# Layer 0 of a two-layer block: weight preparation moved into the layer's own engine programs, x loaded first, and the context's division moved behind the row maxima

## What was changed

There is no weight preparation block any more. Layer 0's own programs hold the work: SyncE asks first for batch 0's part of x and the identity, then for the four attention weights one by one, W2, the Hadamard matrix and the mask, the up weights in two parts, and last for the rest of x. The splits of the weights stand between the steps of batch 0's normalisation and projections on ScalarE, VectorE and GpSimd. Batch 0's q and k projections write to PSUM banks of their own (`psP`) in place of one shared bank. Batch 0's q and k are restacked in two halves of twelve transfers each; heads 0 to 7 wait for the first half alone. The stacked buffers of the two parities are separate, the second pair in the place of raw weights. Independently of that, in step 3 of each batch, VectorE's division of the previous batch's context (`normalise`) stands directly behind the row maxima; before, it stood behind the next batch's low part of x (`x_lo`).

```diff
--- before.py
+++ after.py
@@ -64,8 +64,11 @@
     xlo = sb("xlo", [P, 2, 2, S], F32R)
     ch = [sb("qch", [P, 2, 2, S], F32R), sb("kch", [P, 2, 2, S], F32R)]
     chi, clo = [c[:, 0] for c in ch], [c[:, 1] for c in ch]
-    qst = sb("qst", [P, 2, 2, 8, S], F32R)
-    kst = sb("kst", [P, 2, 8, S], F32R)
+    with ExitStack() as only_at_first:
+        raw_up = only_at_first.enter_context(nc.sbuf_tensor("raw_up", [P, 4, 1024], F32))
+        raw_dn = only_at_first.enter_context(nc.sbuf_tensor("raw_dn", [P, 8, 256], F32))
+    qst1, kst1 = sb("qst1", [P, 2, 8, S], F32R), sb("kst1", [P, 8, S], F32R)
+    qst, kst = [sb("qst0", [P, 2, 8, S], F32R), qst1], [sb("kst0", [P, 8, S], F32R), kst1]
     val = sb("val", [P, 2, 512])
     negmax = sb("negmax", [P, NH, 2])
     den = sb("den", [P, 2, 2, NH])
@@ -111,6 +114,24 @@
     zeroed = sem("zeroed")
     wait_done = t["wait_done"]
+
+    raw = sb("raw_qkvo", [P, 4, 2, 256])
+    fold = [sb("fold0", [P, 8, 256]), raw_dn]
+    had = sb("had", [P, P])
+    psW = [psC, psT[0], psT[1], psF]
+    psP = [psG, psS[0], psM]
+    x0_in, x_in, dn_in, had_in = (sem(n) for n in ("x0_and_ident_in", "x_in", "dn_in", "had_and_mask_in"))
+    qkvo_in, up_in = [sem(n) for n in ("wq_in", "wk_in", "wv_in", "wo_in")], [sem("up_in0"), sem("up_in1")]
+    whi_ok, wlo_ok, wlo_pool_ok = (sem(n) for n in ("weights_hi_by_act", "weights_lo_by_dve", "weights_lo_by_pool"))
+    HI = {"q": 1, "k": 2, "v": 3, "o": 4, "up0": 5, "up1": 6, "dn": 7}
+    LO_DVE = {"q": 1, "k": 2, "up0": 3, "dn": 4}
+    LO_POOL = {"v": 1, "o": 2, "up1": 3}
+    folded, rotated, half_stacked, half_ok = (sem(n) for n in ("folded", "rotated", "half_stacked", "neg_half_ok"))
+    is_first = lambda b: isinstance(b.n, int) and b.n == 0
+    flat = lambda z: z.rearrange("p c n -> p (c n)")
+    columns = lambda z: slice(512 * z, 512 * (z + 1))
+    up_part = lambda name, z: w[name][:].rearrange("p k c n -> p (k c) n")[:, :, columns(z)]
+
     def drive(eng, prepare, step):
@@ -160,24 +181,36 @@
             wait(sp, scores_ok, used)
             sp.sem_inc(wait_done, 1)
             if isinstance(a.n, int) and a.n < 2:
-                sp.wait_ge(zeroed, 2)
+                sp.wait_ge(zeroed, 2 * a.n + 2)
             def to_scratch(i):
                 sp.wait_ge(plo_ok[i], done)
                 sp.dma_start(qk_dram[a.par, i].rearrange("a m p s -> p (a m) s"), ch[i][:].rearrange("p a m s -> p (a m) s").bitcast(F32)).then_inc(stored[i][a.par], 16)
-            at_first = isinstance(a.n, int) and a.n == 0
-            if at_first:
+            def by_halves():
                 to_scratch(0)
                 to_scratch(1)
+                for m in range(2):
+                    for i, dst in enumerate((qst, kst)):
+                        if m == 0:
+                            sp.wait_ge(stored[i][a.par], in_scratch)
+                        for r in range(2):
+                            for c, part in enumerate(((0, 0, 1), (0, 1, 0))[i]):
+                                src = qk_dram[a.par, i, part, m].rearrange("(j r d) s -> r d j s", r=2, d=16)[r]
+                                row = 64 * r + 16 * c
+                                to = dst[a.par][row:row + 16, r, 4 * m:4 * m + 4] if i == 0 else dst[a.par][row:row + 16, 4 * m:4 * m + 4]
+                                sp.dma_start(to.bitcast(F32), src).then_inc(half_stacked if m == 0 else stacked[a.par], 16)
+
+            if is_first(a):
+                by_halves()
+                return
             for i, dst in enumerate((qst, kst)):
-                if not at_first:
-                    to_scratch(i)
+                to_scratch(i)
                 sp.wait_ge(stored[i][a.par], in_scratch)
                 for r in range(2):
                     for c, part in enumerate(((0, 0, 1), (0, 1, 0))[i]):
                         src = qk_dram[a.par, i, part].rearrange("m (j r d) s -> r d (m j) s", r=2, d=16)[r]
                         row = 64 * r + 16 * c
-                        to = dst[row:row + 16, a.par, r] if i == 0 else dst[row:row + 16, a.par]
+                        to = dst[a.par][row:row + 16, r] if i == 0 else dst[a.par][row:row + 16]
                         sp.dma_start(to.bitcast(F32), src).then_inc(stacked[a.par], 16)
         def store_x2(b):
@@ -193,7 +226,21 @@
             if before is not None and h == 10:
                 store_x2(before)
-        drive(sp, restack, step)
+        def prepare(a):
+            tiles = lambda z: z.rearrange("(i p) d -> p i d", p=P)
+            sp.dma_start(x2[:, 0:2], tiles(args["x"])[:, 0:2]).then_inc(x0_in, 16)
+            sp.dma_start(t["ident"][:], args["ident"]).then_inc(x0_in, 16)
+            for i in range(4):
+                sp.dma_start(raw[:, i], args["qkvoT"][i].rearrange("(c p) n -> p c n", p=P)).then_inc(qkvo_in[i], 16)
+            sp.dma_start(raw_dn[:], args["W2T"].rearrange("(c p) d -> p c d", p=P)).then_inc(dn_in, 16)
+            sp.dma_start(had[:], args["hadamard"]).then_inc(had_in, 16)
+            sp.dma_start(t["mask"][:], args["mask"]).then_inc(had_in, 16)
+            for z in range(2):
+                sp.dma_start(raw_up[:, :, columns(z)], args["upT"].rearrange("a (c p) n -> p (a c) n", p=P)[:, :, columns(z)]).then_inc(up_in[z], 16)
+            sp.dma_start(x2[:, 2:16], tiles(args["x"])[:, 2:16]).then_inc(x_in, 16)
+            restack(a)
+
+        drive(sp, prepare, step)
         sp.wait_ge(stacked[0], 192 * (NB // 2))
         sp.wait_ge(stacked[1], 192 * (NB // 2))
@@ -204,23 +251,32 @@
         def x_turn(a):
             pe.wait_ge(xn_ok, 2 * a.n + 2)
             wait(pe, val_ok, a.n)
+            if is_first(a):
+                pe.wait_ge(x0_in, 32)
             for c in range(2):
                 for i in range(2):
                     m = pe.transpose(psM[:, c * S + i * P:c * S + (i + 1) * P], xn[:, i, c * P:(c + 1) * P], t["ident"][:])
             m.then_inc(xT_ok, 1)
         def proj_qk(a, i):
-            pe.wait_ge(xlo_ok if i == 0 else plo_ok[0], a.n + 1)
+            if is_first(a):
+                pe.wait_ge(xlo_ok, 1)
+                pe.wait_ge(wlo_ok, LO_DVE["qk"[i]])
+            else:
+                pe.wait_ge(xlo_ok if i == 0 else plo_ok[0], a.n + 1)
+            out = psP[i] if is_first(a) else psM
             for m in range(2):
                 for c in range(2):
                     wc = (slice(None), i, c, slice(m * P, (m + 1) * P))
-                    last = split3(mm, psM[:, m * S:(m + 1) * S], w["hi"][wc], w["lo"][wc],
+                    last = split3(mm, out[:, m * S:(m + 1) * S], w["hi"][wc], w["lo"][wc],
                                   xhi[:, a.par, c], xlo[:, a.par, c], c == 0, c == 1)
             last.then_inc(proj_ok[i], 1)
         def proj_v(a, before):
             if before is not None:
                 pe.wait_ge(sg_ok, before.n + 1)
+            elif is_first(a):
+                pe.wait_ge(wlo_pool_ok, LO_POOL["v"])
             else:
                 pe.wait_ge(plo_ok[1], a.n + 1)
             for m in range(2):
@@ -231,11 +287,16 @@
         def scores(b, h):
             wait(pe, max_ok, 16 * b.n + h - 1)
-            if h == 0:
+            if is_first(b):
+                if h == 0:
+                    pe.wait_ge(half_stacked, 192)
+                if h == 8:
+                    pe.wait_ge(stacked[b.par], 192)
+            elif h == 0:
                 pe.wait_ge(stacked[b.par], 192 * b.uses)
             out, r, j = psS[h % 2], h % 2, (h // 8) * 4 + (h % 8) // 2
-            mm(out[:, 0:P], qst[:, b.par, r, j, 0:P], kst[:, b.par, j, 0:P], start=True, stop=True, skip_group_check=True)
-            mm(out[:, P:3 * P], qst[:, b.par, r, j, P:2 * P], kst[:, b.par, j, 0:2 * P], start=False, stop=True, skip_group_check=True).then_inc(scores_ok, 1)
+            mm(out[:, 0:P], qst[b.par][:, r, j, 0:P], kst[b.par][:, j, 0:P], start=True, stop=True, skip_group_check=True)
+            mm(out[:, P:3 * P], qst[b.par][:, r, j, P:2 * P], kst[b.par][:, j, 0:2 * P], start=False, stop=True, skip_group_check=True).then_inc(scores_ok, 1)
         def e_turn(b, h):
             pe.wait_ge(exp_ok, 16 * b.n + h + 1)
@@ -257,6 +318,10 @@
         def up(b, j):
             wait(pe, hid_ok, 8 * b.n + j)
+            if is_first(b) and j == 0:
+                pe.wait_ge(wlo_ok, LO_DVE["up0"])
+            if is_first(b) and j == 4:
+                pe.wait_ge(wlo_pool_ok, LO_POOL["up1"])
             for k in range(2):
                 for c in range(2):
                     wc = (slice(None), k, c, slice(j * P, (j + 1) * P))
@@ -300,6 +365,11 @@
             proj_qk(a, 0)
             proj_qk(a, 1)
             proj_v(a, None)
+            pe.wait_ge(folded, 6)
+            pe.wait_ge(had_in, 32)
+            for i in range(4):
+                mm(psW[i][:], had[:], flat(fold[0][:, 2 * i:2 * i + 2]), start=True, stop=True).then_inc(rotated, 1)
+            pe.wait_ge(wlo_ok, LO_DVE["dn"] + 3)
         def step(h, b, a, before):
```

(98 more changed lines are left out.)

## The computation

```
xn = layernorm(x)
q, k, v = xn @ Wq.T, xn @ Wk.T, xn @ Wv.T          # 16 heads of 16 channels
s  = softmax(causal(q @ k.T / 4)) @ v @ Wo.T
g  = silu(fwht(silu(xn @ W1.T) * (xn @ W3.T)) @ W2.T)   # fwht over 1024 hidden channels
x  = x + s * g
```

## The kernel as it stood

| | us |
|---|---|
| time, median of 3 runs | 1364.52 (1363.86 to 1365.32) |
| the profiled execution: its own time | 1362.77 |
| the profiled execution: its span | 1361.0 |
| TensorE matmul busy | 1217.3 (89%) |
| VectorE busy | 946.7 (70%) |
| ScalarE busy | 689.4 (51%) |
| GpSimd busy | 496.1 (36%) |

### One profiled run, no edit

The page is one execution under the profiler, slowest core; times in us unless marked ns, Lnnn a source line. Parts: engine busy times, 40 slices in busy tenths (PEclk is TensorE's granted clock), DMA queues, the critical chain, the costliest instruction groups (busy, mean ns, idle before and its releaser), DMA issues. The chain is left out here.

```text
span 1361.0 us, 28146 instructions
## 1 busy us (share of the span) xinstructions
PE 1217.3 (89%) x8562; PEld 1117.9 (82%) x8563; DVE 946.7 (70%) x2480; ACT 689.4 (51%) x2065; POOL 496.1 (36%) x466
## 2 busy tenths in 40 slices
PE   1499999999994698999999969999999999999994
PEld 0399999999993476999999858888888888888884
DVE  4245554555454786966666658888888888888888
ACT  2166756666672365444444335555555555555554
POOL 4111111111112234766666333334343343433432
PEclk8799999999996798999999989999999999999998
DMA  5544235413405701655555841111111111111112
GB/s 193 78 79 71 49 56 85 81 38 53 85 9 186 301 1 56 180 169 170 169 169 169 134 151 47 47 48 47 46 46 46 46 46 46 46 46 46 31 31 70
DMA packets 80952, 118.05 MB, mean 87 GB/s; under 512 B 10736, under 2 KB 64624, under 8 KB 80880
## 3 DMA queue, kind: packets, MB, share of 16 engines
q1 hardware_dynamic: 64992, 77.39, 21.2%
q0 software_dynamic: 13824, 37.77, 11.2%
q10 hardware_dynamic: 2064, 2.10, 0.4%
HBM read 81.56 MB, written 35.65 MB: 86 GB/s over the span
## 5 line engine op out<-in xcount | busy, mean ns | idle before, releaser
L1357 POOL DMA_INDIRECT yg<-y_scratch,slots x128 | 133.4, 1042 | 320.6 <-DVE mix L1525 206.2
L1458 ACT ACTIVATE e<-psS,negmax 128x256 f32<-128x256 f32 x256 | 118.3, 474 | 234.4 <-DVE negmax L1534 234.3
L1140 POOL DMA_INDIRECT xg<-xn_scratch,ids x160 | 155.0, 969 | 96.2 <-PE psXr L1152 77.4
L1161 PE MATMUL psGr<-xT,wgu 128*128 128x128 f32 x1280 | 171.5, 277 | 2.2 <-ACT xT L1181 1.4
L1161 PEld LDWEIGHTS psGr<-xT,wgu 128*128 128x128 f32 x1280 | 157.0, 193 | 3.9 <-ACT xT L1181 1.6
L536 POOL TENSOR_TENSOR hlo<-hid,hhi 128x256 fp32r<-128x256 f32 x64 | 47.1, 736 | 277.8 <-ACT hhi L367 277.8
L1534 DVE TENSOR_REDUCE negmax<-psS 128x2 f32<-128x512 f32 x128 | 88.5, 692 | 47.8 <-PE psS L641 46.2
L350 ACT ACTIVATE e<-e,negmax 128x128 f32<-128x128 f32 x128 | 51.3, 401 | 135.6 <-DVE negmax L446 135.2
L1509 DVE SCALAR_TENSOR_TENSOR s<-psO,csum,s 128x256 f32<-128x256 f32 x256 | 106.2, 477 | 2.3
L1493 DVE SCALAR_TENSOR_TENSOR probs<-e,rden,probs_first 128x256 f32<-128x256 f32 x128 | 88.5, 732 | 22.3 <-ACT probs_first L1463 22.1
L1170 PE MATMUL psDr<-expert_w,hid_r 128*128 x320 | 96.1, 382 | 0.4 <-DVE hid_r L1217 0.4
(11 more groups left out here) (269 smaller groups left out, 4116.3 us busy)
## 6 DMA issues: line engine op xcount, KB each, us to landing
y_scratch<-y SPq DMA_DIRECT2D x160, 128.0 KB, 1.8
expert_w<-in_experts SPq DMA_DIRECT2D x4, 3072.0 KB, 24.6
raw_head<-in_heads SPq DMA_DIRECT2D x16, 512.0 KB, 3.3
qst<-qk_scratch SPq DMA_DIRECT2D x48, 128.0 KB, 4.6
kst<-qk_scratch SPq DMA_DIRECT2D x48, 128.0 KB, 4.7
qk_scratch<-qch SPq DMA_DIRECT2D x8, 512.0 KB, 2.9
qk_scratch<-kch SPq DMA_DIRECT2D x8, 512.0 KB, 5.8
xg<-xn_scratch,ids POOLq DMA_INDIRECT x160, 3.0
```

Source lines behind the costliest of these rows:

```text
L1140: pool.indirect_dma_start(xg[:, q], None, routed["xn_dram"], bass.IndirectOffsetOnAxis(ap=ids[:, n:n + 1], axis=0)).then_inc(gathered[q], 16)
L1161: m = pe.matmul(psG[b.k % 2][:, P * j:P * (j + 1)], wgu[:, b.k % 2, 256 * c + P * j:256 * c + P * (j + 1)], xT[:, b.k % 2, c * P:(c + 1) * ...
L1357: pool.indirect_dma_start(yg[:, q], None, routed["y_dram"], bass.IndirectOffsetOnAxis(ap=routed["slots"][:, s.head, 2 * s.g + j:2 * s.g + ...
L1458: m = act.activation(e[:, c], psS[b][:, 256 * i:256 * i + 256], ACT.Exp, bias=negmax[:, c:c + 1], accum_out=den[:, c:c + 1])
```

## On the chip

Run time went down by 2.4%.

| | before | after |
|---|---|---|
| time, median, us | 1364.19 (1362.56 to 1365.32, 4 runs) | 1331.24 (1328.88 to 1333.28, 4 runs) |
| the profiled execution, us | 1362.77 | 1332.69 |
| its span, us | 1361.0 | 1330.9 |
| first score product, us | 58.73 | 32.46 |

The ratio is 0.9759, 95% interval 0.9737 to 0.9781: 33 us faster in the medians, 30.1 us between the two profiled executions. The forecast was 1334 us.

A forecast was written before the change was run, and what follows sets the result against it. Until the first score at 58.73 us a chain of transfers and short steps was taken to bound the kernel, then TensorE in layer 0. Sum: 1364.5 - 24.9 (start) - 6 (division) = 1333.6, predicted 1334 us, range 1325 to 1346.

The forecast's parts named there:

- an earlier first score: Start of layer 0: the first score product comes at about 33.8 us in place of 58.73, 24.9 us earlier.
- x first lets the chain run beside the weight transfers: Start of layer 0: batch 0 begins once its own 256 KB are in, at about 4 us; statistics started at 27.02 before.
- The stores queue behind the other inputs, until 22.3 us, and need 3.4 us from there: Batch 0's q and k stores, q's wanted at about 16 us, wait for the rest of x; a store's 3.4 us gives 25.7.
- Half of the heads need half of 16.1 us of loads: Batch 0's restacking: the first half of the heads takes half of 16.1 us; the other lands during heads 0 to 7.
- Weight preparation fits beside it at no cost: Start of layer 0: weight preparation for the layer's second phase fits beside the chain and costs nothing.
- The division's place is worth about 6 us: Division ahead of x's low part on VectorE: removes most of TensorE's 7.2 us wait in seven batches, about 6 us.
- The way to the other side: Division holds VectorE over 4 us in each of seven batches, half transfers take as long as whole; about 1376 us, slower 0.03.
- All that follows shifts as a whole: Everything behind the first score moves earlier as a whole; no size of its own.

## Review

### Why the prediction was right, and which terms were off

The prediction was that the time falls from 1364.5 to 1334 us: 24.9 us from an earlier first score, about 6 us from the division's place. It fell to 1331.24 us. The main cause of the measured outcome is the start: the first score product stands at 32.46 us in place of 58.73, 26.3 of the 30.1 us between the profiled executions. The division's place gave 5.9 us, and TensorE's clock took back 2.8 us at the two ends of layer 0. The 0.7 us behind it are no more than noise: among six traces with the same instructions there that stretch ran from 942.8 to 947.2 us. That the forecast time lies within 3 us of the measured one is luck in part, since the start gave 1.4 us more than its term and the lost 2.8 us had no term.

**x first lets the chain run beside the weight transfers.** Right. The statistics went from 27.02 to 3.77 us. With batch 0's x asked for last and all else as changed, the first score came at 45.50 us and the kernel took 1345.46 us, so x's place alone is worth 13.0 us of the 26.3 in the changed kernel. The other 13.2 us stay without it: 7.7 us in the restacking loads, 4.1 us since the statistics no longer wait for the end of the weight preparation block, and 1.5 us in the small steps between.

**The stores queue behind the other inputs, until 22.3 us, and need 3.4 us from there.** Right in the mechanism; its two numbers were off by nearly as much to either side. The rest of x landed at 23.6 us and not at 22.3, and the first load followed 1.4 us later and not 3.4, at 24.96 us where 25.7 was forecast. q's store, issued at 15.56 us, was followed by the first load only at 24.96, 9.4 us later, where the same step took 3.4 us before. With 1.5 MB of x asked for behind the restacking, that load was issued at 20.58 us, the first score came at 28.68, and the kernel took 1326.32 us, 4.9 us less. The Trainium skill, page "DMA: Bandwidth & Descriptors", section "Queues, rings and completion order", says that on each DMA engine descriptors are consumed in ring order; by that rule a store waits behind the loads issued ahead of it on the same queue, and the trace agrees, with the 4.4 us by which the first load moved, though a store that shared the rate with those loads would fit these 4.4 us too.

**Half of the heads need half of 16.1 us of loads.** Right in direction, off in both of its numbers. The halves' loads took 7.5 us, and the whole set, put back in the changed kernel, 13.6 us with the first score at 38.45 and 1336.31 us. So the halves are worth 6.0 us, and not 8. In the kernel before, the 16.1 us held part of k's store, which was issued 0.4 us ahead of the loads and landed 3.5 us later, and the loads moved 119 GB/s in place of 135. Nor is the half set half of 13.6 us: SyncE needs some 0.47 us for each of its twelve loads, 5.5 of the 7.5 us, and as much for whole ones. That 8 us came near 7.5 was luck. The forecast of the first score, 33.8 us, was 1.3 us late.

**Weight preparation fits beside it at no cost.** Right in the changed kernel, but by little: its last low part ends at 27.4 us, 5 us ahead of the first score, and GpSimd's zeroing (memset) of the second pair of stacked buffers at 32.37, 0.1 us ahead of it. In the kernel with 1.5 MB of x behind the restacking, TensorE waited 1.4 us for the low part. In that one and in the one with x last the memset reached into batch 0, and a VectorE instruction that takes 0.17 us elsewhere took 1.35 and 2.49 us there and ended within 0.03 us of it; that the memset held it is likely, but no run takes it away.

**The division's place is worth about 6 us.** Right in size, 5.9 us: from batch 1's first score to the last, 306.45 us became 300.51, and with the division alone put back it was 306.44 again and the kernel took 1337.99 us. The way was that of the prediction: VectorE stood idle 1.54 us for ScalarE ahead of x's low part, and the division of 0.69 us now lies in that idle time. The count was wrong: it is six batches at 0.95 us in this step, 5.7 of the 5.9 us. The seventh wait, of 0.97 us, belongs to the tail, where there is no next batch and so no low part that stood ahead of the division; 0.85 us of it remain.

**The way to the other side**, a division that holds VectorE for its last head, didn't occur: the products were complete, and VectorE began batch 1's division as the row maxima ended, at 84.95 us. Nor did twelve half transfers take as long as twelve whole ones: 7.5 against 13.6 us.

**All that follows shifts as a whole.** This step missed. Batch 0 took 42.61 us from its first score to batch 1's in place of 41.37, and the tail from the last score to the last context's transposes 9.28 in place of 7.72. In both, TensorE ran at half clock for longer: after the first score 9.5 us in place of 3.1. The instructions of the changed kernel don't always pay for it. The kernel with only the division put back does the same work in batch 0 and took 41.37 us there, with the clock back 4.6 us after the first score. And from batch 7's first score to those transposes the three kernels with whole transfers, with x last and with the rest of x later need 44.6 us, as the kernel before, where the profiled execution of the changed kernel needed 46.2, and the one with the division back 45.6. The prediction had no term for it. Whether the new start makes a late clock more frequent in batch 0 stays open: with whole transfers it was late there too (9.3 us at half, 42.6 us for the batch), and each kernel was traced once. The kernel with x last took 43.1 us there, but not by a late clock, which was back after 2.9 us: TensorE waited 2.1 us for VectorE beside GpSimd's memset, and its clock fell once more behind that wait.

The Trainium skill, page "TensorE: Matmul & The Clock Gate", part 1, says that the point at which the clock comes back varies between runs of the same kernel. No kernel was traced twice here; two kernels with the same instructions in batch 0 had the clock back 9.5 and 4.6 us after the first score, which fits it.

The medians differ by 3 us more than the profiled executions do. The changed kernel's profiled one has a clock of 0.949, the lowest of its four (0.949 to 0.958); what these 3 us are made of no trace here shows.

### What to carry to other kernels

Ask first for what the longest chain of small steps needs, and let the large transfers run beside it; then look at what that chain itself puts on the same queue, since a store issued behind megabytes of input that nobody needs yet waits for them (9.4 us to the dependent load in place of 3.4 here; with 1.5 MB of x moved behind it the first score came 3.8 us earlier). Before moving a small instruction that others wait for, look at the idle time of its engine just ahead of the instruction before it: if that one waits for another engine, the small one fits into the wait and costs nothing. When a stretch is taken as a price for what will become of it, look at what is inside it: the 16.1 us of loads held part of another store, and half the bytes in as many transfers took as long to issue. And count all of the work that is moved ahead of a start, zeroing on GpSimd too: here it ended 0.1 us ahead of the first score.

### What the runs showed of the hardware

The half clock after an idle stretch doesn't last equally long. The same instructions of batch 0 ran at half clock for 9.5 us after the first score in the changed kernel and for 4.6 us in the one with the division put back, and that moved the end of the batch by 1.2 us. What TensorE did before was not quite the same: in the 7.1 us ahead of the first score it was busy for 0.69 us in the first and for 2.04 us in the second. But the length of the idle stretch doesn't put the executions in order: TensorE's last product ended 14.8 us ahead of the first score in the kernel before, 12.6 us with whole transfers, 6.4 us in the changed kernel and 5.1 us with the division back, and the clock was back 3.1, 9.3, 9.5 and 4.6 us after that score.

Issuing can take long too: SyncE needed 7.03 us to issue the 256 KB of x behind all other inputs, which were still under way, where the same transfer took it 0.43 us as the first one. A load of the restacking took it some 0.43 us whether it held 64 or 128 KB.
